# Moving a small slice of work between stages and merging the halves of a 32-step inversion, in a two-layer kernel on one core

## The chip, the cores and the metric

The kernel is one program on one core of a Trainium2 chip. The metric is the device time of one execution in microseconds (us), the median of several; lower is better. The engines run their own instruction queues in order and wait for one another on semaphores: PE (matrix products), DVE (vector), ACT (activations), POOL (a second elementwise engine) and SP (here the queue that issues all transfers).

## The reference

Two layers over x, of 4 sequences x 256 tokens x 256 channels. Each layer is x + mixer(gate(x)) and then x + experts(gate'(x)). The change lies in the mixer of layer 0, a gated delta rule of 16 key heads and 32 value heads of 128, together with one of the gates:

```python
# gate: a forward and a backward scan over t, per channel
ek = exp(min(k, 30)); ekv = ek * v
a_t = a_{t-1} * decay + ekv_t;  b_t = b_{t-1} * decay + ek_t      # and both in reverse
num = nf + nb - ekv + euk * v;  den = df + db - ek + euk          # euk = exp(min(u + k, 30))
out = sigmoid(r) * num / max(den, 1e-8) * (0.8 + 0.2 * tf)
# delta rule: in a chunk, (I - A)^-1 of a unit lower triangular matrix
attn = solve_triangular(eye - A, eye, lower=True, unit_diagonal=True)
v_c = attn @ v_beta; ...
```

k and v of the gate are a side input that does not depend on x, so its scans can be done at any time before the gate is used. The gate used behind the mixer (the second one) is cut into 8 slices of 128 channels x 256 tokens, one for each group of heads.

## The kernel before

Channels lie on the 128 partitions. The delta phase (`delta_phase`) is a loop of NG = 8 groups of 2 key and 4 value heads. Each engine has a function `group(g, ...)`, and the order in each is written out by hand. A group has these stages:

- **decays**, n = 0 to 7: PE makes the gram products (`gram`, L522, L523), the decay exponents (L534 to L539) and, in groups 1 to 7, one output product of the group before; ACT takes exponentials (`decays`, L834, L835); DVE multiplies both into `m` (L1128, L1132, four instructions for one n). PE's `gram(g, n)` waits for DVE's products of n-2. ACT also copies the diagonal 32x32 blocks out (`take_blocks`, L846).
- **inversion**: DVE transposes the blocks into `mt` (L1149), inverts 256 unit lower triangular matrices of 32x32 side by side, by SB - 1 = 31 outer products and subtractions (L1158, L1176, L1179), and transposes the inverse twice (L1188, L1191). Meanwhile PE makes the output gates (L553), transposes v (L547) and begins the next group's projections (L475).
- **solve**: PE merges 32 to 64 to 128 (L561, L572, L574, L581, L585), with projections of the next group between as fillers, and applies the inverse (L590, L596). ACT and DVE evict; DVE convolves the next group's features (`fill`, `convolve`, L1040, three instructions each), 16 halves of 512 columns in all, each behind ACT's `own_tap` (L797).
- **mix**, n = 0 to 7: PE makes the output (L605, L607), the sum of squares (`rms`, L504) and a projection; ACT squares (L976), takes the root of iteration n-2 by a logarithm and an exponential (`root`, L856, L858) and copies a projection (`own_tap`); POOL adds and multiplies (L1270, L1275); DVE normalises n-1 (L1068) and convolves feature half HF + n = 8 + n.

The last group has no next one, so no fillers and no convolutions. The first has no output of a group before; its own v convolutions stand between its decays.

**The slice** of the second gate, `slice_part(k, u)` with u = 0 to 10, one slice a group: part 0 forms the two exponents (L1082, L1083), ACT takes the exponential (`slice_exp_of`, L873), part 1 is three multiplications (L1086 to L1088), parts 2 to 4 and 6 have the four scans (L1090 to L1100), 5 to 8 the sums, ACT forms 1/den by a logarithm and an exponential (`slice_rec_of`, L878, L880), parts 9 and 10 finish. Its intermediates lie in `spare`, four quarters of `mt`. Before, part 0 stands in the decays at n = 2, ACT's exponential at n = 4, and parts 1 to 10 stand in the mix:

```python
for n in range(NU):
    if n == 1 and not last_group:
        take_heads(p)
    for u in ((1, 2, 3, 4, 5, 6), (7, 8), (9, 10))[n] if n < 3 else ():
        slice_part(g, u)
    if n >= 1:
        normalize(g, n - 1)
    fill(HF + n)
```

In the inversion, step j works on rows j+1 to 31 in an upper and a lower half: outer product of the upper, outer product of the lower, subtraction of the upper, subtraction of the lower, each waiting on the count `inv_step` for what it needs.

SP loads, in each group: the gates' weights wz, then it stores the finished slice and loads the next, then, behind the wait for the last `own_tap` of the group's own features, it loads the next feature weights wf, then wo.

Of the kernel before, what the change touches and what calls it, by code (L numbers as in the profile page):

```python
# [7 lines left out]
ALU = mybir.AluOpType  # L8
ACT = mybir.ActivationFunctionType
# [6 lines left out]
P = 128  # L16
B, T, C = 4, 256, 256
# [319 lines left out]
def delta_phase(nc, ctx, a, env, keep):  # L337
# [13 lines left out]
    def sb(name, shape, dt=F32):  # L351
# [50 lines left out]
    y_full, x_full, q_ready, x_ready = (sem(n) for n in ("y_full", "x_full", "q_ready", "x_ready"))  # L402
    blocks_ready, t64_set, placed = sem("blocks_ready"), sem("t64_set"), sem("placed")
    pe_passed, pool_passed = sem("pe_passed"), sem("pool_passed")
    INV_STEPS = 4 * (SB - 2) + 2

    gb, small = sb("slice", [P, 3, T]), sb("front_small", [P, 24])
    slice_in, slice_mu, slice_exp, slice_step, slice_den, slice_rec, slice_done, gate_out = (
# [2 lines left out]
    flat_m, flat_z, flat_zs, flat_mt = (m[:].rearrange("p n x -> p (n x)"), z[:].rearrange("p v t d -> p (v t d)"),  # L411
                                        zs[:].rearrange("p v t -> p (v t)"), mt[:].rearrange("p i c -> p (i c)"))
    spare = [flat_mt[:, i * T:(i + 1) * T] for i in range(4)]

    def load_features(sp, p):
        sp.dma_start(wf[:], a["wf"][ds(p, 1), :, :, :, :].rearrange("o p c f n -> (o p) c f n")).then_inc(wf_in, 16)
# [24 lines left out]
    def sync(sp):  # L441
        def load_slice(k):
            c, s = slice_of(k)
            sp.dma_start(gb[:, 0, :], a["fT"][c * P:(c + 1) * P, s]).then_inc(slice_in, 16)

        def store_slice(k):
            c, s = slice_of(k)
            sp.wait_ge(slice_done, k + 1)
            sp.dma_start(env["gate_dram"][:, c, s], gb[:, 1, :]).then_inc(gate_out, 16)

        def group(g, first, last):
            sp.wait_ge(sel_ready, g + 1)
            sp.dma_start(wz[:], a["wz"][ds(g, 1), :, :, :, :].rearrange("o p c f n -> (o p) c f n")).then_inc(wz_in, 16)
            if not first:
                store_slice(g - 1)
                load_slice(g)
            if not last:
                sp.wait_ge(conv0_ready, (g + 1) * NF * NH)
                load_features(sp, g + 1)

            sp.wait_ge(tr_ready, g * TURNS + 2)
            sp.dma_start(wo[:], a["wo"][ds(g, 1), :, :, :].rearrange("o p v n -> (o p) v n")).then_inc(wo_in, 16)

        front["sync"](sp)
        load_slice(0)
        groups(sp, group)
        store_slice(NG - 1)
        sp.wait_ge(gate_out, 16 * NG)
# [322 lines left out]
    def scalar(act):  # L791
# [83 lines left out]
        def slice_rec_of(k):  # L875

            act.wait_ge(slice_den, k + 1)
            act.activation(gb[:, 2, :], spare[2], ACT.Ln).then_inc(slice_rec, 1)  # L878
            act.wait_ge(slice_rec, 2 * k + 1)
            act.activation(gb[:, 2, :], gb[:, 2, :], ACT.Exp, scale=-1.0).then_inc(slice_rec, 1)  # L880

        def group(g, first, last_group):
            p = g + 1
            def take_tap(n):
                if not last_group:
                    own_tap(p, n)
# [6 lines left out]
            for n in range(GK * B):  # L893
                decays(g, first, n)
                if first and 1 <= n < NU - 1:
                    own_tap(0, HF + n + 1)
                if n == 5:
                    take_blocks(g, 0, range(0, 4), 8)
                if n == 4:
                    slice_exp_of(g)  # L900
            take_blocks(g, 1, range(0, 2), 12)
            take_blocks(g, 1, range(2, 4), 16)

# [31 lines left out]
            def negated64(v):  # L935

                act.wait_ge(y_full, g * GV + v + 1)
                act.mul(t64[64:P, v * TT:(v + 1) * TT, :], banks[2 + v][64:P, :].rearrange("p (k c) -> p k c", k=TT),
                        -1.0).then_inc(evicted, 1)

            act.wait_ge(zeroed, 2)
            for v in range(GV):
                negated(v)
            take_tap(2)
# [11 lines left out]
            negated64(2)  # L956
            take_silu(2)
            negated64(3)
            take_tap(6)
            take_silu(3)  # L960
            for v in range(GV):
# [12 lines left out]
            for n in range(NU):  # L974
                act.wait_ge(mix_full, g * NU + n + 1)
                act.activation(sq[:, n % 3, :], banks[2 + n % 4][:], ACT.Square).then_inc(sq_ready, 1)  # L976
                if n >= 2:
                    root(g, first, n - 2)
                if n >= 1:
                    take_tap(HF + n - 1)  # L980
                if n < 2:
                    take_silu(6 + n)
                if n == 1:
                    act.preload_act_table_set("natural_log_exp_and_others")
                if not last_group:
                    if n == 0:
                        square_k(p, 0)
                    if n == 1:
                        root_k(p, 0)
                if n == 1:  # L990
                    slice_rec_of(g)
                if not last_group:
                    if n == 1:
                        square_k(p, 1)
                    if n == 2:
                        root_k(p, 1)
# [27 lines left out]
    def vector(dve):  # L1024
# [45 lines left out]
        def slice_part(k, u):  # L1070

            c, b = k // B, k % B
            ekv, num, den, back = spare
# [38 lines left out]
        def group(g, first, last_group):  # L1112
# [7 lines left out]
            for n in range(GK * B):  # L1120
# [16 lines left out]
                if first:  # L1137
                    if 1 <= n < NU - 1:
                        convolve(0, HF + n + 1)
                if n == 2:  # L1140
                    slice_part(g, 0)

            if first:
                take_taps(1)
            if not first:
                add_output(g - 1, 0, 4)
                add_output(g - 1, 1, 5)
            dve.wait_ge(blocks_ready, (g + 1) * BLOCKS)
            dve.transpose(mt[:].rearrange("p j i -> p i j"), blocks.rearrange("p n i -> p i n")).then_inc(mt_ready, 1)  # L1149

            dve.wait_ge(inv_set, g + 1)
            dve.wait_ge(mt_ready, g + 1)
            done = g * INV_STEPS
            def outer(j, rows, room):

                n = rows.stop - rows.start
                t = tmp[:, room:room + n * (j + 1)].rearrange("p (i c) -> p i c", i=n)
                return t, dve.tensor_tensor(t, mt[:, j, rows].unsqueeze(2).to_broadcast([P, n, j + 1]),  # L1158
                                            inv[:, j, 0:j + 1].unsqueeze(1).to_broadcast([P, n, j + 1]), ALU.mult)

            for j in range(SB - 1):
                mid = j + 1 + (SB - j) // 2
                upper, lower = slice(j + 1, mid), slice(mid, SB)
                if j == 16 and not first:
                    add_output(g - 1, 2, 6)
                if j > 0:
                    dve.wait_ge(inv_step, done + 4 * j - 1)
                t0, ins = outer(j, upper, 0)
                ins.then_inc(inv_step, 1)
                if j < SB - 2:  # L1170
                    if j > 0:
                        dve.wait_ge(inv_step, done + 4 * j)
                    t1, ins = outer(j, lower, SB * SB // 2)
                    ins.then_inc(inv_step, 1)
                dve.wait_ge(inv_step, done + 4 * j + 1)
                dve.tensor_tensor(inv[:, upper, 0:j + 1], inv[:, upper, 0:j + 1], t0, ALU.subtract).then_inc(inv_step, 1)  # L1176
                if j < SB - 2:
                    dve.wait_ge(inv_step, done + 4 * j + 2)
                    dve.tensor_tensor(inv[:, lower, 0:j + 1], inv[:, lower, 0:j + 1], t1,  # L1179
                                      ALU.subtract).then_inc(inv_step, 1)  # L1180


            def fill(n):
                if not last_group:
                    convolve(p, n)
# [17 lines left out]
            def merged64(v):  # L1203
# [2 lines left out]
                dve.tensor_copy(pT[0:64, v * TT:(v + 1) * TT, 64:P],  # L1206
                                banks[2 + v][0:64, :].rearrange("p (k c) -> p k c", k=TT)).then_inc(x_ready, 1)

            dve.wait_ge(zeroed, 2)
            fill(0)  # L1210
            last_block(0)
            last_block(1)
            fill(1)
            last_block(2)
            last_block(3)
            fill(2)
            fill(3)
            merged64(0)
            fill(4)
            for v in (1, 2, 3):  # L1220
                merged64(v)
            fill(5)
            fill(6)
            for v in range(GV):
                dve.wait_ge(cross_full, g * GV + v + 1)
                dve.tensor_tensor(z[:, v, 1::2, :], z[:, v, 1::2, :], banks[2 + v][:].rearrange("p (s d) -> p s d", s=B),
                                  ALU.subtract).then_inc(crossed, 1)
            fill(7)


            for n in range(NU):
                if n == 1 and not last_group:
                    take_heads(p)
# [779 lines left out]
```

## Time and profile before

| | |
|---|---|
| median of 3 runs | 1582.91 us (1580.26 to 1585.78) |
| profiled execution, its own time | 1580.26 us |
| its span | 1578.4 us |
| PE busy | 1452.6 us, 92% |
| DVE busy | 1155.7 us, 73% |
| ACT busy | 781.6 us, 50% |
| POOL busy | 379.6 us, 24% |
| granted clock, mean | 0.974 |

The delta phase takes the first two thirds of the span. Busy shares are averages over stages with different limits, so they say little about what one stage waits for. The rows below come from the profile of this one execution; times count from the start of the span. Where an engine was idle ahead of an instruction, the bracket at the end of the row says for how long and which instruction ended it.

### The profile page before, as it was taken

What the parts mean: (1) busy time and instruction counts of PE and PEld (TensorE: products, weight loads), DVE (VectorE), ACT (ScalarE), POOL (GpSimd) and SP (SyncE); (2) the same over time, 40 slices, a digit from 0 to 9 for tenths busy, and PEclk for the clock granted to TensorE, in tenths of its full rate; (3) what the DMA queues carried; (4) which work ended last, traced back from release to release, by engine and by line L of the source; (5) the groups of instructions that cost most, each with busy time, mean ns of one, the idle gap of its engine ahead of it and who ended that gap; (6) DMA issues with size and microseconds to landing.
All of it is one profiled execution on the core that took longest, in us unless ns stands there. A gap on an engine that the chain in (4) does not pass through costs nothing. (4 is left out here: it accounts for less than half of the span.)

```text
span 1578.4 us, 23531 instructions
## 1 busy us (share of the span) xinstructions
PE 1452.6 (92%) x8504; PEld 820.1 (52%) x8504; DVE 1155.7 (73%) x2597; ACT 781.6 (50%) x1631; POOL 379.6 (24%) x339
## 2 busy tenths in 40 slices
PE   0687999999999999999999999987899999798998
PEld 0353755765665665575575575664344444344333
DVE  8879889798798888888898888754778878413112
ACT  4357567576676677667667667651221111111111
POOL 4030240150140140141131122151233333001222
PEclk9889999999999999999999999898999999898999
DMA  3000010010010000000000000002111110100111
GB/s 99 0 14 27 16 47 1 16 47 1 16 32 16 16 20 27 16 20 28 15 21 27 15 21 1 16 4 93 33 49 46 36 46 30 67 0 29 37 33 40
DMA packets 17825, 44.11 MB, mean 28 GB/s; under 512 B 3874, under 2 KB 9146, under 8 KB 16698
## 3 DMA queue, kind: packets, MB, share of 16 engines
q1 hardware_dynamic: 17722, 42.74, 8.2%
q8 instruction: 65, 1.06, 0.3%
q14 instruction: 38, 0.31, 0.1%
HBM read 40.63 MB, written 2.10 MB: 27 GB/s over the span
## 5 line engine op out<-in xcount | busy, mean ns | idle before, releaser
L1040 DVE SCALAR_TENSOR_TENSOR conv<-bank,taps,conv 128x510 f32<-128x510 f32 (+2 forms) x384 | 283.9, 743 | 34.9 <-ACT conv L797 25.2
L475 PE MATMUL bank<-rT,wf 128*128 128x512 f32 x512 | 259.0, 622 | 44.7 <-DVE rT L240 44.6
L1549 ACT ACTIVATE ffn_relu<-bank 128x512 f32<-128x512 f32 x100 | 59.7, 597 | 297.9 <-PE bank L1688 297.9
L1707 PE MATMUL bank<-ffn_weighted,ffn_chunk 128*128 128x512 f32 x400 | 190.7, 600 | 1.8 <-DVE ffn_weighted L1666 1.8
L1688 PE MATMUL bank<-rT,ffn_chunk 128*128 128x512 f32 x400 | 191.7, 604 | 0.0
L1666 DVE TENSOR_TENSOR ffn_weighted<-ffn_relu,bank 128x512 f32<-128x512 f32 x96 | 65.8, 687 | 145.5 <-POOL ffn_relu L1520 134.3
L1520 POOL TENSOR_TENSOR ffn_relu<-ffn_relu 128x512 f32<-128x512 f32 x96 | 107.5, 1119 | 247.3 <-ACT ffn_relu L1549 247.3
L475 PEld LDWEIGHTS bank<-rT,wf 128*128 128x128 f32 x512 | 91.7, 195 | 126.9 <-issue 121.1
L1270 POOL TENSOR_TENSOR sq<-sq,qsq 128x512 f32<-128x512 f32 x64 | 82.8, 1295 | 278.4 <-ACT sq L976 277.4
L1688 PEld LDWEIGHTS bank<-rT,ffn_chunk 128*128 128x128 f32 x400 | 77.3, 194 | 96.6 <-issue 96.5
L512 PE MATMUL bank<-zs,wo 128*128 128x512 f32 x256 | 120.8, 603 | 0.0
L553 PE MATMUL bank<-rT,wz 128*128 128x512 f32 x256 | 113.0, 599 | 7.8 <-DVE m L1132 6.6
L1707 PEld LDWEIGHTS bank<-ffn_weighted,ffn_chunk 128*128 128x128 f32 x400 | 73.3, 189 | 82.8 <-issue 73.2
L797 ACT ACTIVATE conv<-bank,taps 128x512 f32<-128x512 f32 x128 | 88.3, 710 | 54.2 <-PE bank L475 53.7
L1291 POOL COPY t<-tmp 32x1024 f32<-32x1024 f32 x16 | 16.5, 1029 | 381.5 <-DVE tmp L1188 381.1
L1275 POOL TENSOR_TENSOR zs<-zs,rs 128x512 f32<-128x512 f32 x64 | 81.6, 1276 | 80.8 <-DVE rs L1068 80.8
L1158 DVE TENSOR_TENSOR tmp<-mt,rs 128x126 f32<-128x126 f32 (+35 forms) x488 | 99.0, 242 | 0.8
L553 PEld LDWEIGHTS bank<-rT,wz 128*128 128x128 f32 x256 | 49.1, 193 | 69.9 <-issue 67.6
L605 PE MATMUL bank<-m,z 128*128 128x256 f32 x256 | 77.8, 386 | 2.6 <-DVE rs L1068 2.5
L522 PE MATMUL bank<-feat 128*128 128x512 f32 x128 | 67.9, 613 | 5.5 <-DVE conv L1040 5.4
L504 PE MATMUL bank<-sq,ones 128*128 128x512 f32 x128 | 66.4, 600 | 1.8 <-POOL sq L1270 1.8
L866 ACT ACTIVATE z<-bank,inv_u 128x128 f32<-128x128 f32 x256 | 66.8, 481 | 0.0
(273 smaller groups left out, 2758.3 us busy)
## 6 DMA issues: line engine op xcount, KB each, us to landing
ffn_chunk<-in_L_chunks_dram SPq DMA_DIRECT2D x25, 512.0 KB
wf<-in_wf_dram SPq DMA_DIRECT2D x8, 1024.0 KB, 4.9
wz<-in_wz_dram SPq DMA_DIRECT2D x8, 512.0 KB, 3.2
wo<-in_wo_dram SPq DMA_DIRECT2D x8, 512.0 KB, 3.3
ffn_spread<-in_L_spread_dram SPq DMA_DIRECT2D x33, 40.0 KB
m<-in_fT_dram SPq DMA_DIRECT2D x2, 512.0 KB, 5.0
xT<-in_xT_dram SPq DMA_DIRECT2D x1, 1024.0 KB, 8.7
slice<-in_fT_dram SPq DMA_DIRECT2D x8, 128.0 KB, 3.0
```

The lines of the kernel that those rows point to most:

```text
L475: ins = pe.matmul(banks[bank_of(p, n)][:], wf[:, c, n // NH, :], rT[:, c, halves(n % NH)], start=(c == 0), stop=(c == CT - 1))
L512: ins = pe.matmul(banks[b][:], wo[:, v, c * P:(c + 1) * P], zs[:, v, halves(h)], start=(v == 0), stop=(v == GV - 1))
L553: last = pe.matmul(banks[n % 4][:], wz[:, c, v, :], rT[:, c, halves(h)], start=(c == 0), stop=(c == CT - 1))
L605: pe.matmul(b[:, i * T:(i + 1) * T], z[:, v, 2 * s, :], m[:, v * B + s, 0:T], start=True, stop=False, skip_group_check=True)
L797: act.activation(conv[:, n % HF, :], banks[bank_of(p, n)][:], ACT.Copy, scale=taps[:, n // NH, KS - 1:KS]).then_inc(conv0_ready, 1)
L1040: dve.scalar_tensor_tensor(acc[:, :, k:], src[:, :, 0:T - k], taps[:, n // NH, KS - 1 - k:KS - k], acc[:, :, k:], ALU.mult, ALU.add).then_inc(
L1158: return t, dve.tensor_tensor(t, mt[:, j, rows].unsqueeze(2).to_broadcast([P, n, j + 1]), inv[:, j, 0:j + 1].unsqueeze(1).to_broadcast([P, ...
L1270: pool.tensor_tensor(out, out, qsq[:, n // 4, halves(n % NH)], ALU.add).then_inc(sum_ready, 1)
L1275: pool.tensor_tensor(out, out, rs[:, n % 3, :], ALU.mult).then_inc(gated, 1)
L1520: pool.tensor_tensor(h2[:, slot, :], hr[:, slot, :], hr[:, slot, :], ALU.mult).then_inc(square_done, 1)
L1688: last = pe.matmul(banks[h][:], chunk[:, slot, c, t * P:(t + 1) * P], rT[:, c, halves(h)], start=(c == 0), stop=(c == CT - 1))
L1707: last = pe.matmul(banks[4 + 2 * c + h][:], chunk[:, slot, CT + t, c * P:(c + 1) * P], hw[:, u, :], start=start, stop=stop, skip_group_che ...
```

## The change

It has four parts, all in the delta phase.

1. **Inversion.** Each of the 31 steps is one outer product and one subtraction over all rows below, each waiting for the instruction just ahead of it. `INV_STEPS`, the count of a group, goes from 122 to 62.
2. **Slice, groups 0 to 6.** Part 0 moves into the mix behind `fill(HF + 4)`, part 1 behind `fill(HF + 6)`, part 2 behind `fill(HF + 7)`. Parts 3 to 8 move into the decays of the next group, one behind each n = 0 to 5, and parts 9 and 10 behind n = 7. ACT's exponential moves into mix iteration 5, its logarithm and exponential into the next group's decays behind n = 6. DVE's block transpose waits for the slice, as `spare` is part of `mt`.
3. **Slice, group 7.** All parts go into the solve stage, with intermediates in `conv`; ACT's exponential stands ahead of its first negation, together with the table load that stood in the mix; the logarithm and exponential stand behind `negated64(3)`.
4. **SP.** The load of the next feature weights goes ahead of the slice's store and load.

```diff
-    INV_STEPS = 4 * (SB - 2) + 2
+    INV_STEPS = 2 * (SB - 1)
+    spare_last = [conv[:, i, 0:T] for i in range(4)]
...
# SP, group
+            if not last:
+                sp.wait_ge(conv0_ready, (g + 1) * NF * NH)
+                load_features(sp, g + 1)
             if not first:
                 store_slice(g - 1)
                 load_slice(g)
-            if not last:
-                sp.wait_ge(conv0_ready, (g + 1) * NF * NH)
-                load_features(sp, g + 1)
...
# ACT, decays
-                if n == 4:
-                    slice_exp_of(g)
+                if n == 6 and not first:
+                    slice_rec_of(g - 1, spare[2])
...
# ACT, solve
             act.wait_ge(zeroed, 2)
+            if last_group:
+                act.preload_act_table_set("natural_log_exp_and_others")
+                slice_exp_of(g)
             for v in range(GV):
                 negated(v)
...
             negated64(3)
+            if last_group:
+                slice_rec_of(g, spare_last[2])
...
# ACT, mix
-                if n == 1:
-                    act.preload_act_table_set("natural_log_exp_and_others")
                 if not last_group:
+                    if n == 1:
+                        act.preload_act_table_set("natural_log_exp_and_others")
+                    if n == 5:
+                        slice_exp_of(g)
...
-                if n == 1:
-                    slice_rec_of(g)
...
# DVE, decays
-                if n == 2:
-                    slice_part(g, 0)
+                elif n < 6:
+                    slice_part(g - 1, 3 + n, spare)
...
+            else:
+                slice_part(g - 1, 9, spare)
+                slice_part(g - 1, 10, spare)
...
+            if not first:
+                dve.wait_ge(slice_done, g)
...
# DVE, inversion
-            for j in range(SB - 1):
-                mid = j + 1 + (SB - j) // 2
-                upper, lower = slice(j + 1, mid), slice(mid, SB)
...
-                t0, ins = outer(j, upper, 0)
-                ins.then_inc(inv_step, 1)
...
-                    t1, ins = outer(j, lower, SB * SB // 2)
...
-                dve.tensor_tensor(inv[:, upper, 0:j + 1], inv[:, upper, 0:j + 1], t0, ALU.subtract).then_inc(inv_step, 1)
...
+            for j in range(SB - 1):
+                n = SB - 1 - j
+                t = tmp[:, 0:n * (j + 1)].rearrange("p (i c) -> p i c", i=n)
+                below = inv[:, j + 1:, 0:j + 1]
...
+                if j > 0:
+                    dve.wait_ge(inv_step, done + 2 * j)
+                dve.tensor_tensor(t, mt[:, j, j + 1:].unsqueeze(2).to_broadcast([P, n, j + 1]),
+                                  inv[:, j, 0:j + 1].unsqueeze(1).to_broadcast([P, n, j + 1]), ALU.mult).then_inc(inv_step, 1)
+                dve.wait_ge(inv_step, done + 2 * j + 1)
+                dve.tensor_tensor(below, below, t, ALU.subtract).then_inc(inv_step, 1)
...
# DVE, solve (group 7 alone)
+            last_slice(0)
             fill(0)
             last_block(0)
             last_block(1)
             fill(1)
+            last_slice(1)
             last_block(2)
             last_block(3)
+            last_slice(2, 3, 4)
             fill(2)
             fill(3)
             merged64(0)
+            last_slice(5, 6)
...
+            last_slice(7, 8)
...
+            last_slice(9, 10)
...
# DVE, mix
-                for u in ((1, 2, 3, 4, 5, 6), (7, 8), (9, 10))[n] if n < 3 else ():
-                    slice_part(g, u)
                 if n >= 1:
                     normalize(g, n - 1)
                 fill(HF + n)
+                if not last_group and n in (4, 6, 7):
+                    slice_part(g, (n - 4 + 1) // 2, spare)
```

## Rows read from the trace of the kernel before

**Rows 1.** The windows: us, busy PE, PEld, DVE, ACT, POOL; clock, DMA.

```profile
483.00:605.00 122.00, 120.12 (x914) 74.49 (x913) 105.30 (x253) 83.77 (x183) 27.77 (x24) 1.00 0.06 21
```

**Rows 2.** The waits of PE there: total us, times, longest us.

```profile
PE bank L522 <- DVE conv L1040: 0.8, 1, 0.8
PE bank L547 <- ACT z L866: 0.7, 2, 0.4
```

**Rows 3.** The timelines of DVE and PE in group 0: start us, us, instruction.

```profile
156.21 2.02 DVE L1188 STREAM_TRANSPOSE tmp<-rs 128x1024 f32<-128x1024 f32 x1
...
158.86 1.20 PE L561 MATMUL bank<-tmp,m 32*32 32x32 f32 x64
```

**Rows 4.** The timeline of DVE in group 3, inversion.

```profile
509.26 0.48 DVE L1158 TENSOR_TENSOR tmp<-mt,rs 128x128 f32<-128x128 f32 x2
...
510.07 0.67 DVE L1048 TENSOR_TENSOR xT<-xT,bank 128x512 f32<-128x512 f32 x1
...
519.95 0.19 DVE L1158 TENSOR_TENSOR tmp<-mt,rs 128x31 f32<-128x31 f32 x1
520.18 0.19 DVE L1176 TENSOR_TENSOR rs<-rs,tmp 128x31 f32<-128x31 f32 x1
520.40 2.01 DVE L1188 STREAM_TRANSPOSE tmp<-rs 128x1024 f32<-128x1024 f32 x1
```

**Rows 5.** The waits of PE in group 7, 969 to 1045 us.

```profile
PE bank L561 <- DVE tmp L1188: 2.2, 1, 2.2
```

**Rows 6.** The timeline of PE, groups 3 and 4.

```profile
524.52 1.20 PE L561 MATMUL bank<-tmp,m 32*32 32x32 f32 x64
...
595.40 1.12 PE L522 MATMUL bank<-feat 128*128 128x512 f32 x2 [0.78 <-DVE conv L1040]
```

**Rows 7.** The timeline of DVE, slice in the mix of group 3.

```profile
558.20 0.42 DVE L1088 TENSOR_TENSOR slice<-slice 128x256 f32<-128x256 f32 x1
558.66 0.69 DVE L1090 TENSOR_TENSOR_SCAN mt<-fac,slice 128x256 f32<-128x256 f32 x1
```

**Rows 8.** The timeline of ACT, mix of group 3, decays of 4.

```profile
581.67 0.69 ACT L797 ACTIVATE conv<-bank,taps 128x512 f32<-128x512 f32 x1 [0.37 <-PE bank L475]
582.91 0.60 ACT L976 ACTIVATE sq<-bank 128x512 f32<-128x512 f32 x1 [0.56 <-PE bank L607]
583.83 0.69 ACT L856 ACTIVATE rs<-bank,cols 128x512 f32<-128x512 f32 x1 [0.33 <-PE bank L504]
...
585.55 0.69 ACT L797 ACTIVATE conv<-bank,taps 128x512 f32<-128x512 f32 x1 [0.37 <-PE bank L475]
...
607.08 0.65 ACT L873 ACTIVATE slice<-slice 128x512 f32<-128x512 f32 x1
```

**Rows 9.** The timeline of DVE, mix of group 3, decays of 4.

```profile
582.39 2.31 DVE L1040 SCALAR_TENSOR_TENSOR conv<-bank,taps,conv 128x510 f32<-128x510 f32 x3 [0.30 <-ACT conv L797]
...
592.39 0.74 DVE L1068 SCALAR_TENSOR_TENSOR rs<-bank,norm_w,rs 128x512 f32<-128x512 f32 x1
593.04 2.30 DVE L1040 SCALAR_TENSOR_TENSOR conv<-bank,taps,conv 128x510 f32<-128x510 f32 x3
...
601.16 0.75 DVE L1128 SCALAR_TENSOR_TENSOR m<-bank,ccol,tmp 128x512 f32<-128x512 f32 x1 [0.72 <-ACT tmp L835]
...
603.46 0.35 DVE L1083 TENSOR_SCALAR slice<-slice,wu 128x256 f32<-128x256 f32 x1
...
606.68 0.75 DVE L1128 SCALAR_TENSOR_TENSOR m<-bank,ccol,tmp 128x512 f32<-128x512 f32 x1 [0.57 <-ACT tmp L835]
...
613.27 0.75 DVE L1128 SCALAR_TENSOR_TENSOR m<-bank,ccol,tmp 128x512 f32<-128x512 f32 x1 [1.63 <-ACT tmp L835]
...
619.36 1.96 DVE L1149 STREAM_TRANSPOSE mt<-sq 128x1024 f32<-128x1024 f32 x1 [0.60 <-ACT sq L846]
```

**Rows 10.** The timeline of ACT, mix of group 7.

```profile
1039.87 1.28 ACT L984 ACT_TABLE_LOAD   x1
```

**Rows 11.** The windows, behind PE's wait in group 7.

```profile
1010.00:1013.50 3.50, 3.50 (x143) 3.50 (x146) 2.27 (x2) 2.31 (x8) 3.09 (x3) 0.50 0.11 25
```

More of the change, by code:

```diff
@@ L873, in slice_exp_of, with slice_rec_of @@
             act.activation(gb[:, 1:3, :], gb[:, 1:3, :], ACT.Exp).then_inc(slice_exp, 1)
-        def slice_rec_of(k):
+        def slice_rec_of(k, den):
             act.wait_ge(slice_den, k + 1)
-            act.activation(gb[:, 2, :], spare[2], ACT.Ln).then_inc(slice_rec, 1)
+            act.activation(gb[:, 2, :], den, ACT.Ln).then_inc(slice_rec, 1)
             act.wait_ge(slice_rec, 2 * k + 1)
@@ L989, in group @@
                         root_k(p, 0)
-                if n == 1:
-                    slice_rec_of(g)
-                if not last_group:
-                    if n == 1:
                         square_k(p, 1)
@@ L1068, in normalize, with slice_part @@
             dve.scalar_tensor_tensor(r, banks[2 + n % 4][:], norm_w[:, 0:1], r, ALU.mult, ALU.mult).then_inc(og_ready, 1)
-        def slice_part(k, u):
+        def slice_part(k, u, room):
             c, b = k // B, k % B
-            ekv, num, den, back = spare
+            ekv, num, den, back = room
             f, ek, own = gb[:, 0, :], gb[:, 1, :], gb[:, 2, :]
@@ L1153, in group @@
             done = g * INV_STEPS
[L1154 to L1159, printed above, removed]
             for j in range(SB - 1):
-                mid = j + 1 + (SB - j) // 2
-                upper, lower = slice(j + 1, mid), slice(mid, SB)
+                n = SB - 1 - j
+                t = tmp[:, 0:n * (j + 1)].rearrange("p (i c) -> p i c", i=n)
+                below = inv[:, j + 1:, 0:j + 1]
                 if j == 16 and not first:
@@ L1166, in group @@
                 if j > 0:
-                    dve.wait_ge(inv_step, done + 4 * j - 1)
-                t0, ins = outer(j, upper, 0)
-                ins.then_inc(inv_step, 1)
-                if j < SB - 2:
-                    if j > 0:
-                        dve.wait_ge(inv_step, done + 4 * j)
-                    t1, ins = outer(j, lower, SB * SB // 2)
-                    ins.then_inc(inv_step, 1)
-                dve.wait_ge(inv_step, done + 4 * j + 1)
-                dve.tensor_tensor(inv[:, upper, 0:j + 1], inv[:, upper, 0:j + 1], t0, ALU.subtract).then_inc(inv_step, 1)
[L1177 to L1180, printed above, removed]
+                    dve.wait_ge(inv_step, done + 2 * j)
[3 more added lines that the diff above has]
+                dve.tensor_tensor(below, below, t, ALU.subtract).then_inc(inv_step, 1)
             def fill(n):
@@ L1207, in merged64, with last_slice @@
                                 banks[2 + v][0:64, :].rearrange("p (k c) -> p k c", k=TT)).then_inc(x_ready, 1)
+            def last_slice(*parts):
+                if last_group:
+                    for u in parts:
+                        slice_part(g, u, spare_last)
             dve.wait_ge(zeroed, 2)
+            last_slice(0)
             fill(0)
```

## The prediction

> **What bounds the kernel now.** I read the windows first, then PE's waits, then the timelines of DVE, ACT and PE through one middle group. The window of the group from 483 to 605 us shows PE busy 120.12 of 122.00 us at a granted clock of 1.00, DVE busy 105.30 [rows 1]. The waits of PE in that stretch are 0.8 for DVE's last convolution and 0.7 for ACT's z [rows 2]; nothing in the mix, the solve or the inversion. So a middle group is PE-bound with almost no idle time in it: any stall put into PE's queue is paid in full, and DVE time saved buys nothing beyond the 0.8 us. DVE's first transpose behind the inversion starts at 156.21 in group 0 [rows 3] and at 520.40 in group 3 [rows 4]: some 121.5 us a group, eight groups. Two groups differ. Group 0 has convolutions between its decays; group 7 has no next group's projections to fill PE, and there PE waits 2.2 us for the inversion [rows 5].
>
> How much cover does DVE have ahead of PE? In a middle group the first transpose starts at 520.40 and takes 2.01, so it ends at 522.41 [rows 4]; PE gets to the first 32x32 products (L561) at 524.52 [rows 6]: 2.1 us of cover. At the end of a mix there is none: PE already waits 0.78 there and goes on at 595.40 [rows 6].
>
> **The inversion.** Before, a step j is four instructions on half the rows; each has one independent instruction between it and what it needs. After, it is two on all rows, each waiting for the one just before. The trace has both spacings. The step at 509.26 with 128 elements an instruction takes 0.81 to 510.07, so 0.20 each [rows 4]. The last step (31 elements) is already a chain: 519.95, 520.18, 520.40, so 0.225 each [rows 4]; the slice's chained instruction of 256 elements lasts 0.42 and the next starts 0.46 after it [rows 7]. Both chained figures fit 0.195 + N/960 us. The half steps fit 0.067 + N/960. Over j = 0 to 30 the elements (31-j)(j+1) sum to 5456, passed over twice, 11.4 us in either form. Before: 122 x 0.073 (a little over 0.067, as small steps space wider) + 11.4 = 20.2, which is the 20.9 from the first outer product to 520.40 less the one output addition inside. After: 62 x 0.195 + 11.4 = 23.5. So 60 instructions fewer cost **+3.2 us** a group. Bounds: if chained instructions of this shape spaced like the independent ones, 62 x 0.067 + 11.4 = 15.6, or -4.6; the upper bound is 0.46 + 0.46 at every step above 128 elements, +4. I take +3.2, since the last step is this very instruction.
>
> On this the Trainium skill has a rule, in "VectorE: DVE Perf Modes", section "The DRAIN you can't avoid": the next Vector instruction starts only when the pipe is empty, and the semaphore costs nothing extra. Read alone, that page makes every instruction cost its full duration with or without a wait, and 60 fewer would save some 9 us a group. The trace disagrees for the half steps: the two outer products of 128 elements take 0.48 together and four such instructions fit into 0.81 [rows 4].
>
> **The slice's exponential on ACT.** It moves to mix iteration 5, behind ACT's copy of feature half 12 (L797, 581.67, 0.69 [rows 8]), and waits for slice part 0, which DVE does in its iteration 4 *behind the convolution of that same half*. That convolution starts at 582.39 and takes 2.31 [rows 9]; part 0 ends 0.55 later (its second instruction is 0.35, its first starts 0.2 before it [rows 9]); so ACT, free at 582.4, sits until about 585.2 and then spends 0.65 [rows 8]. Queued behind on ACT is the square of mix 6: it goes from 582.91 to 585.8. The two roots and the copies follow it; ACT's idle time of 0.33 and 0.37 per iteration [rows 8] soaks up part, so the copy of half 13 (585.55 before) starts near 587.7 and ends at 588.3. From there DVE has no idle time: convolution 2.25, normalisation 0.65 (592.39 to 593.04 [rows 9]), convolution 2.25, slice part 1 (0.33 + 2 x 0.455 = 1.24), 0.65, convolution 2.25: 9.3 us, ending at 597.6 instead of 595.35. PE's last projection (waits for half 13's convolution) loses 0.5 on the way, and PE's second gram waits till 597.6: **PE +2.3 us** in each of the seven mixes. Part 2, a scan of 0.73, goes behind the last convolution, so DVE enters the next decays 3.0 late. Moving parts 1 to 10 out of iterations 0 to 2 frees DVE there and one slice reciprocal on ACT: worth nothing, as PE does not wait in the mix [rows 2].
>
> **The decays of groups 1 to 7.** DVE makes the products of one n in 2.10 and, by its waits of 0.57, gets a new one every 2.7 or so; six iterations gain parts 3 to 8. With 0.73 for a scan (0.69 long [rows 7]) and 0.46 for a chained elementwise instruction of 256 columns they are 0.73, 0.73, 0.91, 0.92, 0.46 and 0.46, in all 4.2; behind the eighth come parts 9 and 10 with 0.91 + 0.38 = 1.3, and part 0 leaves (0.55 and the start of the next product behind it, 0.66). DVE's idle time there was 0.72 and twice 0.57, then 1.63, then 0.60 ahead of the transpose at 619.36 [rows 9], 4.1 in all, nearly all used up. The transpose start moves by 3.0 + 4.2 + 1.3 - 0.66 - 4.0 = **+3.85**. PE's gram n needs the products of n-2, so the last gram goes +3.5. On ACT the slice's logarithm and exponential stand behind decays 6; they end before DVE's part 9.
>
> **PE at L561.** DVE's transposes end 3.85 + 3.2 = 7.05 late, less the 2.1 of cover: PE goes on **+4.95** later than before (3.5 already lost, 1.45 waiting). The convolution that follows finds DVE's idle time, and the next mix starts in step again. So each group from mix to L561 costs 4.95.
>
> **The rest.** Group 0: part 0 leaves its decays (0.55 less the overlap with the product behind it: -0.47), the inversion +3.2; the cover was 158.86 less 158.23 (156.21 + 2.02), 0.63 [rows 3]: +2.1. Group 7: no cover, so the whole +7.05 counts. There ACT's exponential stands before the first negation, behind DVE's second transpose and part 0: about +0.5 for PE, between 0 and 2.3 if it were not half hidden by PE's own products. In its mix the table load of 1.28 and the slice's two reciprocal activations leave ACT ahead of the first root [rows 10]: -2.2, between the table alone, -1.3, and -2.6 with two activations at the 0.65 of the larger exponential [rows 8]. The features' load on SP keeps its own wait, and store and slice load fall behind it with some 80 us to spare: 0.
>
> **Sum.** 2.1 + 6 x 4.95 + 7.05 + 0.5 - 2.2 = 37.2. The profiled execution took 1580.26 (span 1578.4 and 1.9 around it): 1617.4. The median shown is 2.65 above that run, so **1620 us**.
>
> **Rivals.**
> 1. *Chained instructions cost no more than independent ones*: the inversion is 4.6 shorter. PE then waits at L561 for nothing and keeps only 3.5 a group: -0.5 + 6 x 3.5 + 1.4 + 0.5 - 2.2 = +20: 1603. For it: there are 60 instructions fewer. Against: the last step's 0.225 [rows 4]. By the rule of the Trainium skill quoted above the inversion would be some 9 shorter, and the total would still be 1603, as PE does not wait for it.
> 2. *The clock drops in the new stalls*. In group 7 after its 2.2 us wait the granted clock is 0.50 [rows 11]; a wait of 2.3 and one of 1.5 a group could do this seven times each. A 2 to 3 us piece at half clock costs 1 to 2 us more: +10 to +25, 1630 to 1645. Against: around L561 in a middle group dense projections stand on both sides. [...]
> 3. *Not slower*: the slice parts with which DVE begins the mix (7.5 us by the prices above) really stretch the mix, in place of PE. Then taking them out gives up to 7.5 us a group back against 4.95 lost: 7 x -2.55 = -18 gives 1565. It decides from the point where PE idles over 5 us in the mix; it shows none [rows 2].
> 4. *Only the mix stall and the inversion count*, the decays' parts being hidden: 2.3 + 1.1 a group, +26: 1609.
>
> **How the numbers follow.** Forecast 0.60 (own range 1610 to 1630), rival 1 0.06, rival 2 0.18, rival 3 0.05, rival 4 0.09; 0.02 for no visible change. A measurement of this kernel tells about 0.3% (5 us) from nothing. The range runs from rival 1 to most of rival 2: 1603 to 1642. Faster 0.05, same 0.02, slower 0.93.
>
> **What would show it.** Period of DVE's block transpose near 126.8 instead of 121.9; inversion from its first outer product near 24.1 instead of 20.9, starts 0.45 apart at 256 elements; ACT's slice exponential with a wait of about 2.8 for DVE; PE's second gram waiting about 2.6 for the convolution and L561 about 1.5 for the transpose; DVE without idle time in the decays. Wrong it would be if PE showed idle time in the old mix that the profile hides, or if ACT's wait fell in a gap.

## The result, and the profile after

| | before | after |
|---|---|---|
| median | 1583.28 us (1580.26 to 1585.78, 4 runs) | 1670.47 us (1659.79 to 1673.19, 4 runs) |
| profiled execution, its own time | 1580.26 us | 1670.53 us |
| its span | 1578.4 us | 1668.8 us |
| granted clock, mean | 0.974 | 0.934 |
| us at a granted clock of 0.50 | 83.4 | 223.4 |

The change made the kernel slower: by 5.5% by the medians of the table. The ratio 1.0478 (1.0418 to 1.0537) is smaller because it is one of fast executions alone: it leaves out 11 of the changed kernel's 21, which lie more than 1.5% above its fastest. The prediction had 1620 and a range to 1642; the sign was right, the size not, by 50 us. All 21 executions of the changed kernel lay at 1644 to 1648 (2), 1658 to 1661 (5), 1669 to 1673 (12) and 1682 to 1683 us (2), in steps of some 11 to 14 us; what such a step may be is taken up behind the account of the prediction.

The page of the changed kernel: span, busy times, and TensorE's granted clock in tenths, in 40 slices.

```profile
span 1668.8 us, 23052 instructions
...
PE 1516.6 (91%) x8504; PEld 850.2 (51%) x8504; DVE 1128.2 (68%) x2117; ACT 775.9 (46%) x1631; POOL 378.4 (23%) x339
...
PEclk9888799699999889999969999979799999898999
```

DVE is 27.5 us less busy and has 480 instructions fewer (it had 1155.7 us and 2597). PE has the same 8504 instructions and is 64.0 us busier: they became longer. The clock line shows where, dips to 7, 6, 8 and 6 in the delta phase (slices 5, 8, 14 with 15, and 21, counted from 1), where the kernel before has nines. So I cut the delta phase by the starts of DVE's block transpose. Before, the seven periods are 119.8 and six times 121.9 us. After, they are 138.8, 139.2, **127.1**, 138.9, **127.2**, 138.9, **127.5**. The windows of a long and a short group, then of a stretch in each (us, busy PE, PEld, DVE, ACT, POOL; clock, DMA):

```profile
274.40:413.60 139.20, 133.15 (x914) 79.99 (x913) 101.91 (x192) 83.02 (x184) 27.61 (x24) 0.90 0.06 18
413.60:540.70 127.10, 121.79 (x914) 75.23 (x913) 101.75 (x192) 82.97 (x184) 27.58 (x24) 0.99 0.06 20
304.00:331.30 27.30, 27.30 (x337) 14.80 (x336) 11.39 (x18) 8.86 (x20) 4.78 (x5) 0.50 0.07 21
443.10:464.30 21.20, 21.20 (x413) 13.13 (x412) 16.18 (x25) 11.65 (x24) 4.81 (x5) 1.00 0.08 27
```

Both groups have the same 914 products [rows 1]. The long one spends 27.3 us, beginning 1.5 us into its 32x32 products, at a granted clock of 0.50 (the 1.2 GHz level); the short one is at 1.00 from the same point on and issues 413 products in 21.2 us where the long one issues 337 in 27.3. Four groups have such a stretch: it starts at 164.0, 304.0, 570.2 and 836.4. A stretch costs 139.0 - 127.2 = 11.8 us, and 138.8 - 126.3 = 12.5 in group 0 (126.3 is that group without one, in the kernel with two filler products below). The short groups took 127.1 to 127.5, against 126.8 forecast.

The account of the 90.3 us between the profiled executions: 1.8 ahead of the first block transpose; 86.5 in the seven periods, of which 4 stretches are 12.5 + 3 x 11.8 = 47.9 and the rest 38.6; 2.0 from the last block transpose to the end (595.4 against 593.5). Without the stretches it is 42.4, where the sum had 37.2.

PE's waits of the changed kernel (total us, times, longest us):

```profile
PE bank L562 <- DVE tmp L1183: 17.2, 8, 6.2
...
PE bank L476 <- DVE conv L1044: 3.1, 8, 0.4
...
PE bank L523 <- DVE m L1136: 2.0, 3, 0.7
```

L562 is the line of the first 32x32 products (L561 before). The two that matter lie in PE's timeline (start us, us, instruction):

```profile
302.48 1.20 PE L562 MATMUL bank<-tmp,m 32*32 32x32 f32 x64 [1.55 <-DVE tmp L1183]
303.61 1.76 PE L476 MATMUL bank<-rT,wf 128*128 128x512 f32 x2
...
387.69 1.12 PE L523 MATMUL bank<-feat 128*128 128x512 f32 x2 [2.31 <-DVE conv L1044]
...
391.40 1.12 PE L523 MATMUL bank<-feat 128*128 128x512 f32 x2 [0.68 <-DVE m L1136]
...
441.62 1.20 PE L562 MATMUL bank<-tmp,m 32*32 32x32 f32 x64 [1.49 <-DVE tmp L1183]
442.75 1.12 PE L476 MATMUL bank<-rT,wf 128*128 128x512 f32 x2
```

Read the two waits for the transpose together. Both are 1.5 us (1.55 and 1.49). Behind the one at 302.48 the clock falls within 1.5 us (the two projections at 303.61 already take 1.76 in place of 1.12) and stays down; behind the one at 441.62 it doesn't. In groups 1 to 6 the waits are 1.55, 1.49, 1.51, 1.34, 1.51 and 1.27, and the three with a stretch behind them are those of 1.51 and more. The longer wait of 2.31 at L523 has no long stretch behind it in any group, at most a piece of 3.4 us at 0.50 (at 249.3, 515.6, 781.8 and 1048.1). So the length of a wait alone doesn't decide it, and another kernel below has waits of 1.50 with a stretch and without.

ACT and DVE around the slice's parts in the mix, then DVE in the inversion:

```profile
375.27 0.63 ACT L874 ACTIVATE slice<-slice 128x512 f32<-128x512 f32 x1 [2.84 <-DVE slice L1087]
```

```profile
374.69 0.28 DVE L1086 TENSOR_SCALAR slice<-slice 128x256 f32<-128x256 f32 x1
374.89 0.35 DVE L1087 TENSOR_SCALAR slice<-slice,wu 128x256 f32<-128x256 f32 x1
...
415.72 0.19 DVE L1172 TENSOR_TENSOR tmp<-mt,rs 128x31 f32<-128x31 f32 x1
...
426.95 0.42 DVE L1172 TENSOR_TENSOR tmp<-mt,rs 128x256 f32<-128x256 f32 x1
427.41 0.43 DVE L1175 TENSOR_TENSOR rs<-rs,tmp 128x256 f32<-128x256 f32 x1
...
439.55 1.92 DVE L1183 STREAM_TRANSPOSE tmp<-rs 128x1024 f32<-128x1024 f32 x1
```

ACT waits 2.84 us. The inversion runs from 415.72 to 439.55, 23.83 us, against 20.9 in [rows 4], with 0.46 from one instruction of 256 elements to the next.

### The profile page after: what moved, and what is told of

It is laid out like the page before. It is cut to its first block and busy times, and to the rows that moved or that the text cites. A ratio compares the mean times of both kernels' runs of the same rounds, so it can differ in the third digit from the quotient of the medians.

```text
span 1668.8 us, 23052 instructions
## 1 busy us (share of the span) xinstructions
PE 1516.6 (91%) x8504; PEld 850.2 (51%) x8504; DVE 1128.2 (68%) x2117; ACT 775.9 (46%) x1631; POOL 378.4 (23%) x339
## 5 line engine op out<-in xcount | busy, mean ns | idle before, releaser
L476 PE MATMUL bank<-rT,wf 128*128 128x512 f32 x512 | 289.4, 684 | 47.2 <-DVE rT L240 44.1
L476 PEld LDWEIGHTS bank<-rT,wf 128*128 128x128 f32 x512 | 97.4, 210 | 132.7 <-issue 116.5
L1072 DVE SCALAR_TENSOR_TENSOR rs<-bank,norm_w,rs 128x512 f32<-128x512 f32 x64 | 48.0, 750 | 75.0 <-ACT rs L859 74.7
L1175 DVE TENSOR_TENSOR rs<-rs,tmp 128x31 f32<-128x31 f32 (+15 forms) x248 | 85.1, 343 | 8.5
L1172 DVE TENSOR_TENSOR tmp<-mt,rs 128x31 f32<-128x31 f32 (+15 forms) x248 | 84.8, 342 | 8.8
L523 PE MATMUL bank<-feat 128*128 128x512 f32 x128 | 69.0, 621 | 18.3 <-DVE conv L1044 16.2
```

What stands on the lines that cost most here:

```text
L476: ins = pe.matmul(banks[bank_of(p, n)][:], wf[:, c, n // NH, :], rT[:, c, halves(n % NH)], start=(c == 0), stop=(c == CT - 1))
L1172: dve.tensor_tensor(t, mt[:, j, j + 1:].unsqueeze(2).to_broadcast([P, n, j + 1]), inv[:, j, 0:j + 1].unsqueeze(1).to_broadcast([P, n, j + ...
L1175: dve.tensor_tensor(below, below, t, ALU.subtract).then_inc(inv_step, 1)
```

## The experiments

Theory T1: the loss has two parts, the stalls that were forecast and, on top, long stretches at half clock that PE's wait at the first 32x32 products sets off. Rivals: the stall at the end of the mix sets them off, or merging the inversion has a cost of its own. Where a kernel has extra products or reductions, nothing uses their results; no part of the computation is left out.

**The changed kernel with the inversion of before.** It takes away the wait at L562 and keeps the stall of the mix.

```diff
-    INV_STEPS = 2 * (SB - 1)
+    INV_STEPS = 4 * (SB - 2) + 2
...  (DVE, inversion: four instructions on half rows a step, as before)
```

> The changed kernel with the inversion of before (four half-size instructions a step). Two theories for the half-clock stretches of 27.3 us that begin in the changed kernel right behind PE's wait at the first 32x32 products (each costs a group some 12 us). T1: that wait of 1.5 us is the trigger. Then, with the inversion 3.2 us shorter, the wait is gone and the stretches with it; what stays is 3.5 us a group from the mix and the decays: 1604 to 1612 us, period of DVE's block transpose 125.4. T2: the 2.3 us wait at the end of the mix (or the slower decays) is the trigger: the stretches stay, 1640 to 1655 us.

Measured: 1606.61 us (1605.39 to 1609.76), ratio 1.0141 (1.0124 to 1.0158). Its waits of PE:

```profile
PE bank L523 <- DVE conv L1044: 16.2, 7, 2.3
```

The stall of the mix is the same 16.2 us in seven; the wait for the inversion is left in group 7 alone (2.7 us); no long stretch, and the periods are 123.8 to 125.8. Its clock line has nines where the changed kernel's dips were:

```profile
PEclk9888999999999999999999999987999999898999
```

So the stall of the mix, longer than the other, doesn't set off the stretches by itself. Giving back an inversion that is 3 us shorter was worth 64 us.

**The kernel before with the merged inversion alone.** The reverse edit.

> The kernel before with only the inversion merged. The inversion lasts 24.1 us instead of 20.9, so PE waits 1.1 us at the first 32x32 products in the middle groups. T1 (that wait is the trigger): waits cost 6 x 1.1 + 2.6 + 3.2 = 12 us, and half-clock stretches of 27 us begin behind some of them, 12 us each: 1607 to 1660 us. T2 (the wait in the mix is the trigger): no stretches, 1595 us. A third theory, that merging is free or a gain as it has 60 instructions fewer a group: 1575 to 1583 us.

Measured: 1609.28 us (1607.74 to 1612.48), ratio 1.0148 (1.0131 to 1.0165). PE's timeline in groups 0 and 4:

```profile
164.89 1.31 PE L561 MATMUL bank<-tmp,m 32*32 32x32 f32 x47 [2.43 <-DVE tmp L1173]
...
670.72 1.20 PE L561 MATMUL bank<-tmp,m 32*32 32x32 f32 x64 [0.97 <-DVE tmp L1173]
```

In the middle groups the inversion uses up the 2.1 us of cover and makes a wait of 0.97; none of these six has a stretch, and their periods are 122.9 to 123.4. Group 0 has a wait of 2.43, behind it 30.7 us at 0.50, and a period of 136.0. So the merging is slower by itself, with fewer instructions, and a wait of a microsecond here is harmless to the clock.

**The changed kernel with PE's wait filled.** In groups 0 to 6, PE makes unused products of 512 columns ahead of the half projection that stands before its wait for the transpose. Nothing gets earlier; PE only has work in the wait.

```diff
                     else:
                         pe.wait_ge(out_added, g * 4 + n - 3)
+                    for _ in range(4 if n == 2 else 0):
+                        pe.matmul(banks[bank_of(p, 2)][:], wf[:, 0, 1, :], rT[:, 0, halves(0)], start=True, stop=True)
                 half(p, n, c)
```

> The changed kernel; in groups 0 to 6 PE makes four more products of 512 columns (results not used, 0.43 us each at full clock, 1.7 in all) ahead of the projection half that stands before its wait for the transpose. They fill the 1.5 us wait. T1: no wait, so no 27 us stretch; the period is 127.3 us in every group and the time 1617 to 1625 us, though PE does 12 us more work. T2: the stretches stay, 1665 to 1675 us. If added work simply adds: 1682 us.

Measured: 1637.0 us (1632.58 to 1638.82), ratio 1.033. No long stretch. My expectation had mis-sized the filler: one such f32 product is two passes and takes 0.86 us, so four are 3.4 us in a wait of 1.5 and make each group 1.9 longer (periods 127.3 to 129.5). The kernel was still 33 us faster than the changed one. With two products, which fit the wait:

> As the run with four products more ahead of PE's wait, but two. One 512-column product in this type is two passes and costs PE 0.86 us, so four were 3.4 us and overfilled the 1.5 us wait: their period was 128.8. Two are 1.7 us and overfill it by 0.2. T1 (the wait at the first 32x32 products is what starts the long half-clock stretches): period 127.3 everywhere, no 27 us stretch in groups 0 to 6, 1617 to 1628 us, some 45 below the changed kernel with more work in it. If the four products helped only because they hid something else, the stretches come back: 1650 to 1675.

Measured: 1626.38 us (1624.27 to 1628.62), ratio 1.0281 (1.0265 to 1.0296). PE in a group of it:

```profile
543.52 1.88 PE L687 MATMUL bank<-rT,wf 128*128 128x512 f32 x4
545.24 1.02 PE L476 MATMUL bank<-rT,wf 128*128 128x512 f32 x2
546.19 1.20 PE L562 MATMUL bank<-tmp,m 32*32 32x32 f32 x64
```

L687 is the filler; L562 now shows no idle time (in group 0, where the wait was the longest, 0.74 us of it is left). No long stretch in any group, periods 126.3 to 127.9:

```profile
PEclk9888999999999999999999999988999999898999
```

The kernel does more work than the changed one and is **44 us faster**. What it loses against before, 44 us, is the loss without stretches: 42.4 by the account above.

**The kernel before, made late.** The old inversion stays; behind it DVE makes five unused reductions, each waiting for the one before, some 3.4 us in all.

```diff
+    LATE = 5
+    INV_STEPS = 4 * (SB - 2) + 2 + LATE
...
+            late = Chain(dve, inv_step, done + INV_STEPS - LATE)
+            for _ in range(LATE):
+                late(dve.reduce_sum(pad[:, 0:4], rT[:, 0, 0:512].rearrange("p (a b) -> p a b", a=4), AX_X))
             dve.wait_ge(inv_step, done + INV_STEPS)
```

> The kernel before, with five chained reductions of 512 columns on DVE (results not used, about 0.7 us each, 3.4 us in all) between the last step of the inversion and its transposes. It makes the transposes late without merging anything. PE then waits about 1.3 us at the first 32x32 products. T1: as the merged inversion alone, or a little over it: 1607 to 1660 us, with 27 us stretches at half clock. T2: 1597 us and no stretches.

Measured: 1637.26 us (1636.25 to 1646.67), ratio 1.0345 (1.0309 to 1.038). PE's timeline, and the windows of the stretch behind it and of the same place one group on:

```profile
423.70 1.20 PE L563 MATMUL bank<-tmp,m 32*32 32x32 f32 x64 [1.50 <-DVE tmp L1193]
424.83 1.22 PE L477 MATMUL bank<-rT,wf 128*128 128x512 f32 x2
425.98 1.92 PE L563 MATMUL bank<-tmp,m 32*32 32x32 f32 x64
```

```profile
425.70:453.00 27.30, 27.30 (x337) 14.88 (x336) 11.96 (x19) 9.71 (x20) 4.30 (x5) 0.50 0.07 21
561.30:588.60 27.30, 26.77 (x465) 19.14 (x465) 21.27 (x33) 14.42 (x28) 4.28 (x5) 1.00 0.06 22
```

The stretch of 27.3 us is here without any part of the change, made by a wait of 1.50: the 64 products that took 1.20 take 1.92. One group on, behind the same wait of 1.50 (at 559.28), PE does 465 products in 27.3 us instead of 337. It comes in groups 2 and 4 and, after a wait of 2.9, in group 0; the periods are 135.6 to 136.2 with it and 123.4 to 124.2 without.

**The same with three reductions.**

> The kernel before with three chained reductions on DVE (about 2.1 us) between the inversion and its transposes. The cover at the first 32x32 products in a middle group is 2.1 us, so PE waits 0 to 0.1 there; only groups 0 and 7 lose, 1.5 and 2.1 us. If lateness costs only beyond the cover: 1587 to 1590 us, period 121.9 to 122.0, no 27 us stretch in the middle groups. If any DVE work added here is paid in full: 1601.

Measured: 1591.24 us (1590.33 to 1597.48), ratio 1.0064 (1.0043 to 1.0085). Lateness that just uses up the cover costs little: groups 2 to 6 show no wait at L563 and have periods of 122.0 to 122.6. Group 1 has one of 0.47 and a period of 123.8, group 0 one of 1.45. None of them has a stretch.

**The slice's exponential one iteration later**, in mix iteration 6 behind the copy of feature half 13, on top of the old inversion.

```diff
-                    if n == 5:
-                        slice_exp_of(g)
...
+                    if n == 6:
+                        slice_exp_of(g)
```

> The changed kernel with the inversion of before, and ACT's slice exponential one mix iteration later (behind the copy of iteration 6), where DVE's part 0 is long done. Theory of the prediction: ACT's wait of 2.8 us vanishes, the last convolution of the mix is late by slice part 1 alone (1.24), PE's second gram waits 2.0 less 0.8 instead of 2.3 to 2.6, and the 0.4 us at the projection goes: 1.1 to 1.5 us a group less, 1606.6 - 9 = 1596 to 1600 us, period 124.3. Rival: ACT's wait hides in idle time and DVE's added parts alone make the mix late: 1604 to 1608, period 125.5.

Measured: 1600.73 us (1597.26 to 1604.07), ratio 1.0116 (1.0097 to 1.0135), 5.9 us under the kernel without this edit. (The two were measured beside different executions of before: the losses against these are 21.9 and 18.1 us, some 4 apart. In the traces the seven periods are 6.8 us shorter in all.) ACT's exponential no longer waits:

```profile
596.42 0.62 ACT L874 ACTIVATE slice<-slice 128x512 f32<-128x512 f32 x1
```

But PE's waits at the second gram only go from 16.2 to 14.2 in seven:

```profile
PE bank L523 <- DVE conv L1044: 14.2, 7, 2.0
```

Two things stand here together. ACT's 2.84 us cost the projections' waits (3.3 to 0.2 us) and some of the gram's, about 0.8 a group. The larger part of the gram's wait comes from DVE's own queue. In this trace DVE passes from the last convolution but one to slice part 1 and on to the normalisation and the last convolution without idle time:

```profile
602.67 0.42 DVE L1090 TENSOR_TENSOR mt<-slice 128x256 f32<-128x256 f32 x1
...
603.92 0.75 DVE L1072 SCALAR_TENSOR_TENSOR rs<-bank,norm_w,rs 128x512 f32<-128x512 f32 x1
```

Part 1 takes 1.25 us, and PE's wait of 2.03 is 1.25 longer than the 0.78 of before. That it is this part alone wasn't tried.

**What may be kept.** Group 7's slice in the solve stage is the one part with a gain in the sum. Alone, on the kernel before:

```diff
# ACT and DVE, group 7: slice parts and both activations in the solve, as in the change;
# groups 0 to 6, the inversion and SP as before
```

> The kernel before with only group 7's slice in the solve, as the changed kernel has it, and nothing else: no swap, its own inversion, the slice order of groups 0 to 6. The run with the swap came out level, and its period was 122.2 to 122.3 instead of 121.9, so the swap cost 7 x 0.35 = 2.4 us. Without it the prediction's term for group 7 (table load and reciprocal out of the mix -2.2, ACT's exponential ahead of the first negation +0.5) gives 1580 to 1582 us against 1583.5. If that term was mis-sized: no difference.

Measured: 1581.9 us (12 runs, 1575.51 to 1584.79), ratio 0.9992 (0.998 to 1.0004). In the traces, counted from the last block transpose, group 7's applied inverse starts 0.7 later and its last sum of squares ends 1.6 earlier. The total can't tell that gain from nothing. With DVE's last convolution of a mix ahead of the last normalisation but one as well:

```diff
+                if n == NU - 1:
+                    fill(HF + n)
                 if n >= 1:
                     normalize(g, n - 1)
-                fill(HF + n)
+                if n < NU - 1:
+                    fill(HF + n)
```

> The kernel before, its inversion and its slice order kept in groups 0 to 6, with two edits. Group 7's slice goes into the solve as in the changed kernel (-2.2 us by the prediction). In the other groups' last mix iteration DVE convolves half 15 ahead of normalisation 6, so the convolution PE waits for 0.8 us ends up to 0.65 us sooner: 7 x 0.3 to 0.6 us. Together -3 to -6 us: 1578 to 1581 us against 1584. If the swap only turns one wait into another (the output product then waits for the normalisation): -2 us or nothing.

Measured: 1581.84 us (11 runs), ratio 0.9995 (0.9985 to 1.0005). The wait moves rather than goes:

```profile
PE bank L523 <- DVE m L1138: 4.3, 7, 0.6
...
PE bank L523 <- DVE conv L1046: 3.3, 7, 0.5
```

Before it was 5.4 us in seven for the convolution alone, and the periods are 122.2 where they were 121.9: the swap costs more than it gives. Without the swap, and with two unused products in group 7's wait for the inversion:

```diff
+            if last_group:
+                for _ in range(2):
+                    pe.matmul(banks[0][:], wf[:, 0, 0, :], rT[:, 0, halves(0)], start=True, stop=True)
             pe.wait_ge(tr_ready, g * TURNS + 1)
```

> The same, and in group 7 PE makes two products of 512 columns (results not used, 0.86 us each) in its wait of 2.2 us at the first 32x32 products. T1 in the form 'the wait alone drops the clock': the granted clock stays 1.00 through the 32x32 products, and the stage, 16.2 us from its first product to its first applied inverse at 0.50, takes 13 to 14: 2 to 3 us less than the run beside it. If small products without projections between them hold the clock down by themselves, the wait being only part of it: the drop comes a few us later and the time is level.

Measured: 1579.88 us (12 runs, 1578.26 to 1584.57), ratio 0.9987 (0.9976 to 0.9997). Windows around group 7's stage from its first 32x32 products (at 1014.30 and at 1013.38) to its first applied inverse, without and with the filler:

```profile
1014.30:1030.50 16.20, 15.30 (x448) 15.12 (x448) 11.65 (x21) 10.40 (x25) 6.29 (x6) 0.58 0.11 35
```

```profile
1013.00:1029.00 16.00, 14.16 (x448) 13.87 (x448) 11.46 (x22) 10.77 (x27) 6.28 (x6) 0.68 0.11 36
```

The clock still falls, for 10.2 us in place of 13.7, and the stage takes 15.6 us in place of 16.2, not the 13 to 14 expected. The filler leaves 0.52 us of the wait of 2.23, so this doesn't tell a drop made by the small products themselves from one made by what is left of the wait. This version has the lowest median, 0.13% below the kernel before by the ratio, which is under the 0.3% that a measurement tells.

## Why the prediction was wrong, by its steps

- **The clock drops in the new stalls (rival 2): this step failed.** The prediction put it as "A 2 to 3 us piece at half clock costs 1 to 2 us more: +10 to +25, 1630 to 1645", with a chance of 0.18, and left it out of the sum. The runs show a stretch of 27.3 us that costs 11.8 to 12.5, and it comes behind three of the six waits of 1.3 to 1.55 us in groups 1 to 6 and behind the one of 2.4 in group 0: 47.9 us. The forecast's terms alone would have come to 1582.9 + 42.4 = 1625, inside its own range.
- **Where that size could have been read.** [Rows 11] show 3.5 us at 0.50 behind group 7's wait; I took the window I had cut for the length of the drop. A longer window of the same trace of before shows the drop to be 13.7 us long. That is still half of the 27.3 that came, and no middle group of before had a wait of this length to read it from:

```profile
1009.00:1022.70 13.70, 12.21 (x388) 12.04 (x389) 4.96 (x7) 7.86 (x23) 6.19 (x6) 0.50 0.13 42
```

- **"Dense projections stand on both sides".** This was the reason against the drop. The kernels that waited 1.5 us show that projections around the small products don't prevent it; those whose wait was filled show that having no wait, or less than a microsecond of it, does.
- **Inversion +3.2:** 23.83 against 20.9, +3.0; spacing of 0.46 at 256 elements. Right, and with it rival 1 falls: the merged inversion alone makes the kernel slower. The Trainium skill, "VectorE: DVE Perf Modes", section "The DRAIN you can't avoid", has the semaphore cost nothing extra, and also has an instruction that isn't held start earlier. The spacings of these rows agree with the second and disagree with the first as a rule for merging independent instructions into a chain.
- **ACT's wait of 2.8 and the mix:** 2.84. PE waits 2.31 at the second gram where 2.6 was forecast. Right in size. The exponential moved one iteration later gave only 4 to 7 us back, so the chain by way of ACT was the smaller part and DVE's queue the larger.
- **Decays, cover, L561:** PE waits 1.27 to 1.55 at L562 where 1.45 was forecast; in group 0 the wait is 2.4 where 2.1 was. DVE has almost no idle time left in the decays: one wait of 0.76 us in those ahead of group 2. The period without a stretch is 127.1 to 127.5 where 126.8 was forecast. Each of these periods holds one of the pieces of 3.4 us at 0.50, at the grams, which the sum had not; the waits of 0.68 for DVE's products at L523, not in the sum either, all lie in the long periods.
- **Group 7:** from its block transpose to the end +2.0 where the sum had 3.2 + 0.5 - 2.2 = +1.5. PE's wait at L562 there grew from 2.2 to 6.2 us and its half-clock stretches from 13.7 and 13.7 to 17.1 and 17.1.
- **Rival 3** (the slice's parts stretch the old mix) and **rival 4** (the decays hidden) have nothing for them: no group got shorter, and the decays' idle time was used up.

What stays open is why a wait of 1.5 us sets off a stretch in one group and not in the next. Over all kernels, in groups 0 to 6: waits of about 1.0 us at the first 32x32 products, 0 of 6; of 1.3 to 1.55, 5 of 13 (3 of 6, 2 of 6 and 0 of 1); of 2.4 to 2.9, 3 of 3; of less than 0.8 or none, 0. Among the 13 the longer ones have the stretches, with one exception: 5 of the 6 from 1.502 to 1.547 us, 0 of the 7 from 1.269 to 1.498. But of two waits of 1.503 in the kernel made late one has a stretch behind it and one has none, so the length isn't all, and a few thousandths of a us in single traces carry no rule. In the changed kernel's trace each of the three middle stretches and the one of group 7 comes in the group behind a mix whose end had the 3.4 us piece at 0.50, and the groups without that piece had none. The piece isn't needed: the kernel made late has no such piece, and two stretches in its middle groups. Nor is it enough: the kernel with the inversion of before has three pieces, no wait for the transpose behind them and no stretch. Whether it helps to set one off wasn't tried.

Stretches that come or don't come would also explain the steps between executions of the changed kernel, if they differ in how many stretches they have. The mean granted clock of each execution bears on it. With the two levels 1.00 and 0.50 it makes an estimate of the time at half clock: 154 to 158 us in the group of 1644 to 1648, 189 to 199, 213 to 224, and 245 to 252 in that of 1682 to 1683. Each step in time goes with some 26 to 36 us more at half clock, about one stretch of 27.3. Where the stretches lie was read in one trace of each kernel alone.

## What to carry to other kernels

Before you price a new wait of PE by its own length, look in the trace of before at the granted clock behind the waits that PE already has, and follow it to the end of the drop; a wait of 1.3 to 1.55 us cost 12 more here in 5 of 13 places. Where an engine must be late ahead of a stage of small products, give PE something to do in the wait, even work that nobody uses: two idle products a group were worth 44 us. And don't merge two independent halves into one chained instruction for the count's sake, unless the instruction cost saved is more than the chain's.

## What the runs showed of the hardware

- At a wait of PE of 1.5 to 2.9 us the granted clock can go from 1.00 to 0.50 (2.4 to 1.2 GHz), 1.4 to 2.0 us after PE has resumed in the middle groups and from 0.3 us before to 0.8 us after it in group 0, and stay there for 27.3 to 30.7 us with PE busy all the time (27.30 of 27.30 us). All these stretches begin in the solve stage, at the end of the wait or among the 32x32 products with projections between that follow it. The Trainium skill, "TensorE: Matmul & The Clock Gate", section "HAM oscillation", describes a kernel whose clock drops again behind each of its loop's waits, which last some 3 to 5 us there; here shorter waits did it too, those of 1.5 us in some places and not in others.
- Waits of 2.3 us at the grams, between larger products, cost no more than 3.4 us at 0.50.
- DVE: the same TENSOR_TENSOR of 256 elements starts 0.46 us after its predecessor if it needs its result. Over an inversion, 62 chained instructions take 3.0 us longer than 122 of half the size of which every other is independent.
- One f32 product of 512 columns takes 0.86 us at a granted clock of 1.00 in these fillers (two from 543.52 to 545.24).
